# Three quarters of the second edge stage's row gathers issued during the attention stage and kept in memory

## The diff under test

Of every round of 16 edge tiles, the gathers of the last 12 are made in `mix`, 348 in all, as soon as all rows `y` are in memory. They land in a buffer of 16 rows per partition (`far`) in batches of 8. Each batch is stored to a new memory tensor `g_dram`, the store of a batch being issued by GpSimd behind the third gather of the next one. `second_edges` loads these rows back through the SyncE queue, four tiles at a time, beside the weights; the first 4 tiles of each round are still gathered there. In `mix`, turning the rows and making `y` becomes a loop of its own in front of the rest, with `y` scaled on VectorE and no longer on ScalarE; tiles are overlaid to make room, and a zero fill moves from GpSimd to VectorE. In `second_edges` the products of two tiles become three VectorE instructions of other shapes (256, 384 and 384 elements for two tiles), made four tiles ahead and no longer two, the last of them placed between two adds; `prod` has 8 slots and no longer 4. `SHARED` is empty, so all branches on it are inert.

```diff
+FAR = UN // 2
+EARLY = ROUNDS * (UN - GM)
+BATCHES = -(-EARLY // FAR)
+SHARED = ()
...
+        self.g_dram = nc.dram_tensor("g_rows", (P, EARLY, D), F32, kind="Internal").ap()
...
+def far_count(b):
+    return min(EARLY - b * FAR, FAR)
+def gather_far(c, pool):
+    def store(b):
+        h, n = b % 2, far_count(b)
+        pool.wait_ge(c.s_far[h], (b // 2 * FAR + n) * 16)
+        pool.dma_start(c.g_dram[:, b * FAR:b * FAR + n, :], c.far[:, h * FAR:h * FAR + n, :]).then_inc(c.s_put[h], 16)
+    for b in range(BATCHES):
+        if b >= 2:
+            pool.wait_ge(c.s_put[b % 2], b // 2 * 16)
+        for u in range(far_count(b)):
+            e = b * FAR + u
+            j = e // (UN - GM) * UN + GM + e % (UN - GM)
+            c.nc.gpsimd.indirect_dma_start(
+                out=c.far[:, e % UN, :], out_offset=None, in_=c.y_dram,
+                in_offset=bass.IndirectOffsetOnAxis(ap=c.dst_all[:, j:j + 1], axis=0)).then_inc(c.s_far[b % 2], 16)
+            if u == 2 and b:
+                store(b - 1)
+    store(BATCHES - 1)
...
-        zr = sb("mx_zr", [NP_, 3, D])
-        zt_all = sb("mx_zt", [P, 2 * 2 * 4 * NP_])
-        yr = sb("mx_yr", [NP_, 3, 2, P])
+        zt_all = sb("mx_zt", [P, 16 * QC + 2 * (NS + 2) * P])
...
+        zt = zt_all[:, 0:2 * N].rearrange("p (k n) -> p k n", k=2)
+        qn = zt_all[:, 2 * N:2 * N + 8 * NP_].rearrange("p (r n) -> p r n", r=2)
+        shf = zt_all[:, 0:16 * QC].rearrange("p (r s n) -> p r s n", r=2, s=8)
+        bd_all = zt_all[:, 16 * QC:16 * QC + 2 * (NS + 2) * P]
+        bd = bd_all.rearrange("p (k s e) -> p k s e", k=2, s=NS + 2)
+        mt = ke_all[:, 2 * (NS + 2) * HC:4 * (NS + 2) * HC].rearrange("p (k f) -> p k f", k=2)
+        zr = kv_all[0:NP_, 0:3 * D].rearrange("p (u f) -> p u f", u=3)
+        wy = work[:, 0, 0:4 * P].rearrange("p (k f) -> p k f", k=2)
+        qsq = qsq_all[:, :].rearrange("p (r n) -> p r n", r=2)
+        yr = qsq_all[0:NP_, 0:3 * D].rearrange("p (u k f) -> p u k f", u=3, k=2)
...
-            pool.wait_ge(s_zero, 3)
-            nc.gpsimd.memset(bd[:, :, :, :], 0.0).then_inc(s_zero, 1)
+            for u in range(3):
+                pool.wait_ge(s_yd[u], 16 * ((NT + 2 - u) // 3))
+            gather_far(c, pool)
...
+            for t in range(NT):
+                sp.wait_ge(s_y, t + 1)
+                sp.dma_start(c.y_dram[t * NP_:(t + 1) * NP_, :],
+                             yr[:, t % 3, :, :].rearrange("p a b -> p (a b)")).then_inc(s_yd[t % 3], 16)
             for t in range(STEPS + 1):
-                if t < NT:
-                    sp.wait_ge(s_y, t + 1)
-                    sp.dma_start(c.y_dram[t * NP_:(t + 1) * NP_, :],
-                                 yr[:, t % 3, :, :].rearrange("p a b -> p (a b)")).then_inc(s_yd[t % 3], 16)
                 for j in due(t, 3):
                     put(j)
             sp.wait_ge(s_qd, NQ * 8 * 16)
+            sp.wait_ge(s_mq, NQ)
...
             def first_products(t):
                 act.wait_ge(s_my, t + 1)
-                if t >= 3:
-                    act.wait_ge(s_yd[t % 3], t // 3 * 16)
-                y3 = BY[0:NP_, :].rearrange("p (k f) -> p k f", k=2)
-                nc.scalar.activation(yr[:, t % 3, :, :], y3[:, :, 0:P], ACT.Copy, scale=MUL ** -0.5)
+                y3 = bank[4 + t % 2][0:NP_, :].rearrange("p (k f) -> p k f", k=2)
                 nc.scalar.activation(c.z[:, t, :].rearrange("p (k f) -> p k f", k=2), y3[:, :, P:2 * P],
-                                     ACT.Copy, scale=MUL ** -0.5).then_inc(s_y, 1)
+                                     ACT.Copy, scale=MUL ** -0.5).then_inc(s_sc, 1)
...
             load(1)
-            for t in range(STEPS):
+            for t in range(NT):
                 if t + 2 < NT:
                     load(t + 2)
+                first_products(t)
+            for t in range(STEPS):
                 if t < NT:
-                    first_products(t)
                     square_k(t)
...
+            def rows_out(t):
+                dve.wait_ge(s_my, t + 1)
+                dve.wait_ge(s_sc, t + 1)
+                if t >= 3:
+                    dve.wait_ge(s_yd[t % 3], t // 3 * 16)
+                y3 = bank[4 + t % 2][0:NP_, :].rearrange("p (k f) -> p k f", k=2)
+                v.tensor_scalar(yr[:, t % 3, :, :], y3[:, :, 0:P], MUL ** -0.5, None, ALU.mult).then_inc(s_y, 1)
...
             turned(0)
-            for t in range(STEPS):
+            for t in range(NT):
                 if t + 1 < NT:
                     turned(t + 1)
+                rows_out(t)
+            for t in range(STEPS):
                 if t < NT:
                     biased(t)
...
+            dve.wait_ge(s_mq, NQ)
+            v.memset(bd_all, 0.0).then_inc(s_bz, 1)
...
+            def rows_of(t):
+                pe.wait_ge(s_zt, t + 1)
+                if t >= 2:
+                    pe.wait_ge(s_y, t - 1)
+                for k in range(2):
+                    r = mm(bank[4 + t % 2][0:NP_, k * D:k * D + D], zt[:, k, t * NP_:(t + 1) * NP_], wy[:, k, :],
+                           start=True, stop=True)
+                r.then_inc(s_my, 1)
...
             turn(0)
-            for t in range(STEPS):
+            for t in range(NT):
                 if t + 1 < NT:
                     turn(t + 1)
+                rows_of(t)
+            pe.wait_ge(s_y, NT)
+            for t in range(STEPS):
...
-        prod = sb("e1_prod", [P, 4, 8, MUL])
+        prod = sb("e1_prod", [P, 8, 8, MUL])
...
+        def own(engine, u):
+            two, to = slice(u, u + 2), prod[:, u % 8:u % 8 + 2, :, :]
+            return engine.tensor_tensor(to[:, :, 4:7, :], bcast(w[:, two, 2:3, :], [P, 2, 3, MUL]),
+                                        g[:, two, MUL:].rearrange("p t (d f) -> p t d f", d=3), ALU.mult)
...
                     sp.dma_start(w[:, k * GM:(k + 1) * GM, :, :].rearrange("p t b f -> p (t b f)"),
                                  flat(c.w_dram, g_)).then_inc(s_wl[k], 16)
+                    if isinstance(i, int) and i == 0 and k == 1:
+                        for h in range(2):
+                            sp.wait_ge(c.s_put[h], 16 * ((BATCHES + 1 - h) // 2))
+                    if k:
+                        e = i * (UN - GM) + u - GM
+                        sp.dma_start(g[:, k * GM:(k + 1) * GM, :], c.g_dram[:, bass.ds(e, GM), :]).then_inc(s_gl[k], 16)
...
-            gather_rows(c, pool, c.y_dram, [g[:, u, :] for u in range(UN)], s_prod, 2, s_got)
+            def near(i):
+                if i:
+                    pool.wait_ge(s_prod, (i - 1) * (UN // 2) + GM // 2)
+                    if of_shared(2):
+                        pool.wait_ge(s_shared, (i - 1) * NSH + of_shared(2))
+                for u in range(GM):
+                    j = i * UN + u
+                    nc.gpsimd.indirect_dma_start(
+                        out=g[:, u, :], out_offset=None, in_=c.y_dram,
+                        in_offset=bass.IndirectOffsetOnAxis(ap=c.dst_all[:, j:j + 1], axis=0)).then_inc(s_gl[0], 16)
+            near(0)
+            for i in range(ROUNDS):
+                for p in range(UN // 2):
+                    if p == 3 and i + 1 < ROUNDS:
+                        near(i + 1)
...
                     dve.wait_ge(s_wl[k], i * 16 + 16)
-                for t in range(u, u + 2):
-                    dve.wait_ge(s_got[t], (i + ROUNDS) * 16 + 16)
-                two, to = slice(u, u + 2), prod[:, u % 4:u % 4 + 2, :, :]
+                    dve.wait_ge(s_gl[k], (i + 1) * (GM * 16 if k == 0 else 16))
+                two, to = slice(u, u + 2), prod[:, u % 8:u % 8 + 2, :, :]
                 v.tensor_tensor(to[:, :, 0:8:7, :], w[:, two, 0:4:3, :],
                                 bcast(g[:, two, 0:MUL].unsqueeze(2), [P, 2, 2, MUL]), ALU.mult)
-                for t in range(2):
-                    r = v.tensor_tensor(to[:, t, 1:7, :].rearrange("p (b d) f -> p b d f", b=2),
-                                        bcast(w[:, u + t, 1:3, :].unsqueeze(2), [P, 2, 3, MUL]),
-                                        bcast(g[:, u + t, MUL:].rearrange("p (d f) -> p d f", d=3).unsqueeze(1),
-                                              [P, 2, 3, MUL]), ALU.mult)
-                r.then_inc(s_prod, 1)
+                if u // 2 not in SHARED:
+                    own(v, u)
+            def vectors(u):
+                two, to = slice(u, u + 2), prod[:, u % 8:u % 8 + 2, :, :]
+                v.tensor_tensor(to[:, :, 1:4, :], bcast(w[:, two, 1:2, :], [P, 2, 3, MUL]),
+                                g[:, two, MUL:].rearrange("p t (d f) -> p t d f", d=3), ALU.mult).then_inc(s_prod, 1)
...
             def tile(i, u, last):
-                if u % 2 == 0:
-                    if u % OG == 0 and not (last and u == UN - OG):
-                        one_hots(i * UN + u + OG, u + OG)
-                    if not (last and u == UN - 2):
-                        products(i + (u + 2) // UN, (u + 2) % UN)
+                ahead = not (last and u >= UN - 4)
```

(97 more changed lines are left out.)

## The computation

```python
xn = _layernorm(x)
x = x + _L1_gnn_ref(xn, ...) + _L1_mix_ref(xn[None], ...)[0]
x = x + _L1_ffn_ref(_layernorm(x)[None], ...)[0]

# _L1_gnn_ref: 64 scalars and 64 vectors of 3 per node
ys = xs @ w1_s * inv                            # rows that the edges gather
yv = einsum('nud,uv->nvd', xv, w1_v) * inv
es, ev = ys[dst], yv[dst]                       # one row of 256 per edge
m0a = wA * es * sh0
m0b = wD * einsum('eud,ed->eu', ev, sh1) * INV_SQRT3
m1a = wB[:, :, None] * es[:, :, None] * sh1[:, None, :]
m1b = wC[:, :, None] * ev * sh0[:, :, None]
ns, nv = segment_sum(concat(m0a, m0b), src), segment_sum(concat(m1a, m1b), src)
# then scaled by degree, one product with w2, a norm

# _L1_mix_ref: attention of second order, 8 heads of 32
y = A * einsum('bhni,bhnj,bhije->bhne', qn, qn, kv_mod) + ... 
```

## The kernel as it stood

| quantity | before |
|---|---|
| time, median of 3 runs | 3159.12 us (3149.3 to 3171.51) |
| time of the profiled execution | 3168.11 us |
| span of the profiled execution | 3166.3 us |
| TensorE busy | 2048.2 us (65%) |
| VectorE busy | 1797.2 us (57%) |
| GpSimd busy | 1488.5 us (47%) |
| ScalarE busy | 1035.1 us (33%) |
| gathers of the second edge stage, first and last start | 2084.3 and 2699.0 us |
| HBM traffic | 244.06 MB read, 92.96 MB written |

### Its profile

How to read it: one execution, slowest core, us unless ns; L and a number is a source line. 1 busy time by engine, 2 the same in 40 slices (tenths; PEclk the granted TensorE clock), 3 DMA queues, 4 the chain that set the end, 5 groups by cost and what they waited for, 6 DMA issues and landing times. The chain is left out here.

```text
span 3166.3 us, 56740 instructions
## 1 busy us (share of the span) xinstructions
PE 2048.2 (65%) x15503; PEld 1458.1 (46%) x15503; DVE 1797.2 (57%) x3851; ACT 1035.1 (33%) x3259; POOL 1488.5 (47%) x1511
## 2 busy tenths in 40 slices
PE   5440000079888898787688779966665565647997
PEld 1330000044444444665544368855555555635665
DVE  7610000055555555576489968878888887575332
ACT  1000000045554554232244310036555555411333
POOL 0877777666776667000000000047777777002554
PEclk8555555578898888888899889989999999858999
DMA  3100000055666556200001155456666666242333
GB/s 141 46 6 6 6 7 6 17 191 190 195 200 195 193 192 172 53 8 18 22 27 34 35 112 112 103 191 205 199 198 199 195 197 183 30 149 81 56 57 47
DMA packets 168660, 338.47 MB, mean 107 GB/s; under 512 B 40824, under 2 KB 103531, under 8 KB 168040
## 3 DMA queue, kind: packets, MB, share of 16 engines
q1 hardware_dynamic: 99944, 197.35, 19.6%
q0 software_dynamic: 68608, 139.81, 18.1%
HBM read 244.06 MB, written 92.96 MB: 106 GB/s over the span
## 5 line engine op out<-in xcount | busy, mean ns | idle before, releaser
L543 POOL DMA_INDIRECT e_g<-y_rows,dst_all x464 | 472.3, 1018 | 653.8 <-POOLq L1359 510.2
L543 POOL DMA_INDIRECT g<-z_rows,dst_all x464 | 441.0, 950 | 196.3 <-issue 131.0
L306 POOL DMA_INDIRECT rec_sorted<-rec_in,row x416 | 418.1, 1005 | 200.3 <-issue 130.7
L1963 ACT ACTIVATE e_ohs<-e_oh,rec 128x64 f32<-128x64 f32 x1392 | 359.3, 335 | 272.4 <-PE bank L2038 158.0
L2032 PE MATMUL bank<-e_prod,e_oh 128*64 128x128 f32 x928 | 197.4, 296 | 255.4 <-DVE e_prod L1994 248.6
L737 PE MATMUL bank<-ident,e_attr 128*32 128x128 f32 x116 | 36.0, 310 | 468.6 <-DVE e_w L686 450.3
L714 DVE TENSOR_TENSOR acc<-acc,bank 128x129 f32 x464 | 134.5, 290 | 303.4 <-PE bank L769 169.1
L682 DVE TENSOR_TENSOR x<-x,z 125x6400 f32<-125x6400 f32 x1 | 6.8, 6826 | 429.3 <-PEq L171 429.3
L769 PE MATMUL bank<-g,oh 128*64 128x129 f32 x1856 | 218.3, 326 | 48.3 <-DVE acc L714 37.5
L651 ACT ACTIVATE g<-g,rec 128x256 f32<-128x256 f32 x464 | 233.6, 504 | 26.1 <-DMA g<-z_rows,dst_all 22.9
L737 PEld LDWEIGHTS bank<-ident,e_attr 128*32 128x32 f32 x116 | 11.2, 96 | 498.2 <-DVE e_w L686 451.0
(11 more groups left out here) (428 smaller groups left out, 5171.7 us busy)
## 6 DMA issues: line engine op xcount, KB each, us to landing
w_rows<-e_wout SPq DMA_DIRECT2D x116, 512.0 KB
e_w<-w_rows SPq DMA_DIRECT2D x116, 512.0 KB
mx_shf<-q_rows SPq DMA_DIRECT2D x192, 125.0 KB, 3.2
ex_w<-in_L_ffn_W SPq DMA_DIRECT2D x16, 512.0 KB, 10.2
rec<-rec_sorted SPq DMA_DIRECT2D x2, 3712.0 KB, 12.1
g<-z_rows,dst_all POOLq DMA_INDIRECT x464
e_g<-y_rows,dst_all POOLq DMA_INDIRECT x464
rec_sorted<-rec_in,row POOLq DMA_INDIRECT x416, 2.1
```

The source lines that it names most:

```text
L306: nc.gpsimd.indirect_dma_start(out=c.rec_dram, out_offset=bass.IndirectOffsetOnAxis(ap=row[0:n, t:t + 1], axis=0), in_=rec_in[0:n, t, :], ...
L543: nc.gpsimd.indirect_dma_start(out=slots[j % UN], out_offset=None, in_=table, in_offset=bass.IndirectOffsetOnAxis(ap=c.dst_all[:, j:j + 1] ...
L1963: r = nc.scalar.activation(ohs[:, u % 4, d, :], oh[:, u % (2 * OG), :], ACT.Copy, scale=flat(rec, j)[:, R_SH + 1 + d:R_SH + 2 + d])
```

## A guess before measuring

VectorE was to limit the second edge stage and GpSimd's moved gathers and stores to end the attention; 3159 us less 85 in the edge stage plus 70 in the attention gave 3144 us, range 3098 to 3195 us.

## Measured

Change in run time: +0.97%.

| quantity | before | after |
|---|---|---|
| time, median | 3156.97 us (4 runs, 3149.3 to 3171.51) | 3196.24 us (4 runs, 3190.63 to 3201.45) |
| ratio to before, 95% interval | | 1.0097 (1.0064 to 1.0131) |
| span of the profiled execution | 3166.3 us | 3199.1 us |
| attention: its first fill to the fill of the next stage's accumulator | 518.7 us | 650.0 us |
| second edge stage: that fill to the last add | 630.7 us | 539.8 us |

The kernel became about 1% slower. The two stages that the change touches account for it: the attention grew by 131.3 us and the second edge stage shrank by 90.9 us, together +40.4 us, and the medians differ by 39.3 us.

What follows compares the result with a forecast made beforehand.

Steps and rivals of the forecast that it cites:

- The limit and the gain in the edge stage: Second edge stage: VectorE replaces GpSimd as limit at 1.14 us a tile; 464 tiles fall from about 615 to 530 us.
- It now waits for all rows y, an estimated 60 us: Attention: GpSimd waits for all rows y, an estimated 60 us from the stage's start, before issuing gathers and stores.
- At 1.32 us each, stores taken like gathers, that is 517 us: Attention: GpSimd's 348 gathers and 44 stores, each at the edge stage's 1018 ns plus about 0.30 us issue, take 517 us.
- 70 were forecast: Attention: the stage, ending only when GpSimd is done, grows from about 510 to 580 us, by 70.
- Its own compute, longer by an estimated 45 us, stays hidden beneath that: Attention: the separate first loop lengthens compute by an estimated 45 us, hidden beneath GpSimd's gathers and stores.
- The stated way to the other side, full DMA engines: Attention: saturated DMA engines delay query loads and gathers; stage grows 135 us, time 3209 us; slower by over 1% had chance 0.22.

## Afterwards

### Why the prediction was wrong

It said 3144 us, slightly faster; the medians went from 3156.97 to 3196.24 us.

**Main cause.** The change turns GpSimd, idle in the attention before, into the engine that ends it. It issues 348 gathers and 44 stores there, which takes it 584 us after a start of 55 us, and VectorE had done its last add 96.8 us before it could start on the next stage. The attention grew from 518.7 to 650.0 us, more than the 90.9 us that the second edge stage gave back. That this work is the cause is shown by moving fewer gathers: with half of them moved and not three quarters, GpSimd finished in the attention ahead of the others, the attention took 561.6 us and the kernel 3119.56 us against 3167.91 us before (ratio 0.9838).

**The limit and the gain in the edge stage: right.** The prediction had VectorE take over from GpSimd at 1.14 us a tile and 85 us won. Measured: 1.14 us a tile and 90.9 us. With no gathers moved but the new products kept, the stage took 620.8 us, so 81.0 us come from moving gathers and 9.9 us from the products.

**"It now waits for all rows y, an estimated 60 us": right**, 55 us from the first fill to the first gather.

**"At 1.32 us each, stores taken like gathers, that is 517 us": this step failed**, the term for GpSimd's work in the attention, mis-sized by 67 us: it measured 584 us. It carried the price of a gather from the edge stage into a stage where GpSimd has other neighbours. Its parts: 348 gathers took 1159 and not 1018 ns on average, +49 us; waiting for gathers and stores to land, which the sum did not have, +51 us; the 44 stores took 580 and not 1018 ns, -19 us; issue between instructions was 103.7 and not 118 us, -14 us. So the attention grew by 131.3 us where 70 were forecast, and the change lost time.

Why a gather took longer can be read from the trace of after. Grouped by the VectorE instruction that ran beside most of the gather's first 0.95 us (worked out from the two engines' timelines):

```
VectorE beside the gather                         gathers   mean us   longest
products of keys, both operands in SBUF                66     1.512      1.98
products of queries, both operands in SBUF             52     1.589      1.94
reciprocals, one operand in SBUF                       58     0.962      1.12
nothing                                                92     0.951      0.98
```

The other 80 stood beside smaller instructions and took just under 1 us on average, 1.27 us at most. All 76 gathers that took more than 1.3 us overlapped one of the two kinds of products.

The 118 gathers beside the large products cost 0.55 to 0.64 us extra each on average, some 70 us. Against the prediction this shows as 49 us, since its 1018 ns came from a stage where the gathers were stretched a little already: 211 of the 464 there stood beside short products of two SBUF operands (0.55 us) and took 1.07 us on average. Here is one such place in the timeline of after:

```profile
1995.94 0.95 POOL L572 DMA_INDIRECT far<-y_rows,dst_all  x1 [0.30 <-issue]
1996.01 4.52 DVE L1788 TENSOR_TENSOR mx_work<-mx_zt 128x1000 f32<-128x1000 f32 x4
1997.20 1.93 POOL L572 DMA_INDIRECT far<-y_rows,dst_all  x1 [0.30 <-issue]
```

The first of these gathers began 0.07 us ahead of the products and took 0.95 us; the next began among them and took 1.93 us.

Two more rows of after speak against the DMA engines as the cause of the stretching. They are gathers alone (stretch in us; GpSimd's busy us and count; granted clock, DMA share, GB/s), in a stretch with VectorE at work and in one almost without it, at nearly the same DMA share (0.54 and 0.58):

```profile
1700.00:1750.00 50.00, 38.21 (x32) 0.86 0.54 182
...
2100.00:2150.00 50.00, 35.65 (x38) 0.60 0.58 200
```

1.19 us each in the first, 0.94 us in the second. With those products made fills, all 348 gathers took 958 ns on average at a DMA share of 1.05; with a quarter of the bytes gathered and the share at 0.63 they still took 1129 ns. The stores, which carry no list of rows in SBUF, were never held up, not the 14 beside those products either: 576 ns median, 621 ns at most.

The Trainium skill, "SBUF — State Buffer", section "Who interferes with whom", says that a VectorE instruction with two SBUF inputs contends with a GpSimd instruction that reads SBUF, not with one that only writes it. The trace agrees for the gather, whose row numbers lie there (0.95 against 1.5 to 1.6 us); that it is the reading of them that waits is argued and not shown. The same section adds that such a multiply did not stall a GpSimd-issued DMA in its probe; that matches the plain stores here (621 ns at most) but not the indirect gathers, and for those the measurement decides.

**"Its own compute, longer by an estimated 45 us, stays hidden beneath that": right for this change.** The compute ended 553 us after the first fill, against 516 us before, so it was longer by 37 us: some 24 us came from the split loops, as with no gathers moved, and 13 us beside the gathers. It set nothing, since GpSimd's end at 639 us after that fill lay far behind it.

**Not in the sum:** 10.6 us from GpSimd's last store to the next stage's first fill, where 3.1 us lay between VectorE's last add and that fill before. The last store had landed 2.4 us after GpSimd was done with it; what fills some 5 us more no run shows. And the attention by the marks used here was 518.7 and not 510 us before.

**The stated way to the other side, full DMA engines, did set in, and cost a part of the time.** The prediction feared that gathers, stores and query loads would delay each other until the attention grew by 135 us. The share was 1.01 from 1850 us to 2105 us where the kernel before had 0.50 while it evaluated its queries. In that stretch GpSimd waited 37 us for landings; the other 14 of its 51 us fell behind it, in front of its last three stores. With a quarter of the bytes gathered and an eighth stored, at a share of 0.63, the waits in that stretch were 1.4 us, yet the attention took 617.9 us, 32 us less than with the change and still 99 us more than before. With the stretching of the gathers gone instead, by fills in place of the large products, it took 606.9 us. In both, GpSimd alone still ended the stage. So neither the full DMA engines nor the stretching made the loss by itself; no run takes away both. The forecast of 3209 us for this case came close to the measured time by luck: the stage grew by nearly the 135 us named, but most of it was GpSimd's own work.

### What to carry to other kernels

Work moved onto an idle engine is free only up to that stage's own length: compare the sum of what is moved, waits for landings included, with the stage's compute, and move the amount at which both end together. Here the edge stage was at VectorE's pace with half of the gathers moved already (543.2 us against 539.8 us with three quarters), so the last quarter bought 3.4 us and cost 88.4 us. Besides these two only the kernel with none moved was run, so the best amount is not known. The price of an instruction belongs to its neighbours as well: take it from a stretch in which the same engines work beside it, and look for the engine that is alone at work where all others' idle time is named "issue" before a barrier.

### What was not expected of the hardware

An indirect gather issued by GpSimd took 0.95 to 0.97 us on average beside an idle VectorE, fills or reciprocals, and 1.5 to 1.6 us beside 1.2 us multiplies of two SBUF operands (1.98 us at most); the plain store took 0.57 to 0.62 us throughout. With the store's rows cut from 1024 to 128 bytes, an eighth of the bytes, that instruction took longer, 937 against 580 ns; its 8 rows per partition then no longer lay back to back, so it moved more and smaller pieces. And with gathers at 958 ns, GpSimd lost 25 of the 70 us gained to longer waits for landings (76.0 against 51.1 us), at a DMA share of 1.05.
